# Mixture-of-experts stage: two load buffers for the raw weights, low parts made in their place, ScalarE's weight casts moved behind the gelus

## The diff under test

The raw weights get two buffers each, at the addresses of the two low parts: the subtraction writes its result over its input. A load now waits for the product that last read this buffer. ScalarE casts both weights at the end of its round. VectorE makes the first weights' low part in one instruction behind the x work, and the second weights' in quarters, between the quarters of the hidden split, for the tile of part(0) where it was part(1) at the end of the round.

```diff
-            w1, w2 = here("w1", [P, KD * HM]), here("w2", [P, HB * D])
-            w1_hi, w1_lo = here("w1_hi", [P, 2, KD * HM], F32R), here("w1_lo", [P, 2, KD * HM], F32R)
-            w2_hi, w2_lo = here("w2_hi", [P, 2, HB * D], F32R), here("w2_lo", [P, 2, HB * D], F32R)
+            def loaded_and_low(what, shape):
+
+                loaded = here(what, shape)
+                offset = nc.sbuf_base - 4 * shape[1] * shape[2]
+                return loaded, nc.alloc_sbuf_tensor_at("e_" + what + "_lo", shape, F32R, offset=offset)
+
+            w1_hi, w2_hi = here("w1_hi", [P, 2, KD * HM], F32R), here("w2_hi", [P, 2, HB * D], F32R)
+            w1, w1_lo = loaded_and_low("w1", [P, 2, KD * HM])
+            w2, w2_lo = loaded_and_low("w2", [P, 2, HB * D])
...
@@ SyncE
-                        wait(sp, w1_ready, 4 * m)
-                        sp.dma_start(w1[:], m_w1[one, :, :, :].rearrange("a p k n -> p (a k n)")).then_inc(w1_in, 16)
+                        wait(sp, hid, HB * (m - 1))
+                        sp.dma_start(w1[:, u, :], m_w1[one, :, :, :].rearrange("a p k n -> p (a k n)")).then_inc(w1_in[u], 16)
...
-                        wait(sp, w2_ready, m)
-                        sp.dma_start(w2[:], m_w2[one, :, :, :].rearrange("a p k n -> p (a k n)")).then_inc(w2_in, 16)
+                        wait(sp, made, 2 * (m - 1))
+                        sp.dma_start(w2[:, u, :], m_w2[one, :, :, :].rearrange("a p k n -> p (a k n)")).then_inc(w2_in[u], 16)
...
@@ TensorE
-                        pe.wait_ge(w1_ready, (m + 1) * 4)
+                        pe.wait_ge(w1_ready, m + 1)
...
-                        pe.wait_ge(w2_ready, m + 1)
+                        pe.wait_ge(w2_ready, (m + 1) * 4)
...
@@ VectorE, inside the loop over q, behind the hidden split of part(1)
-                        if part(2):
-                            m, u = part(2)
+                        if part(0):
+                            m, u = part(0)
                             if q == 0:
-                                dve.wait_ge(w1_hi_ready, m + 1)
-                            dve.tensor_tensor(w1_lo[:, u, of], w1[:, of], w1_hi[:, u, of], ALU.subtract).then_inc(w1_ready, 1)
+                                dve.wait_ge(w2_hi_ready, m + 1)
+                            dve.tensor_tensor(w2_lo[:, u, of], w2[:, u, of], w2_hi[:, u, of], ALU.subtract).then_inc(w2_ready, 1)
...
                         dve.tensor_tensor(xt_lo[:, u, :], xt[:], xt_hi[:, u, :], ALU.subtract).then_inc(x_ready, 1)
+                        dve.wait_ge(w1_hi_ready, m + 1)
+                        dve.tensor_tensor(w1_lo[:, u, :], w1[:, u, :], w1_hi[:, u, :], ALU.subtract).then_inc(w1_ready, 1)
...
-                    if part(1):
-                        m, u = part(1)
-                        dve.wait_ge(w2_hi_ready, m + 1)
-                        dve.tensor_tensor(w2_lo[:, u, :], w2[:], w2_hi[:, u, :], ALU.subtract).then_inc(w2_ready, 1)
...
@@ ScalarE, ahead of the gelus
-                    if part(2):
-                        m, u = part(2)
-                        act.wait_ge(w1_in, (m + 1) * 16)
-                        wait(act, hid, HB * (m - 1))
-                        act.copy(w1_hi[:, u, :], w1[:]).then_inc(w1_hi_ready, 1)
...
@@ ScalarE, behind the gelus and the store
+                    if part(2):
+                        m, u = part(2)
+                        act.wait_ge(w1_in[u], uses(m, u, 16) + 16)
+                        wait(act, hid, HB * (m - 1))
+                        act.copy(w1_hi[:, u, :], w1[:, u, :]).then_inc(w1_hi_ready, 1)
                     if part(1):
                         m, u = part(1)
-                        act.wait_ge(w2_in, (m + 1) * 16)
+                        act.wait_ge(w2_in[u], uses(m, u, 16) + 16)
                         wait(act, made, 2 * (m - 1))
-                        act.copy(w2_hi[:, u, :], w2[:]).then_inc(w2_hi_ready, 1)
+                        act.copy(w2_hi[:, u, :], w2[:, u, :]).then_inc(w2_hi_ready, 1)
```

More of the change, by code:

```diff
@@ L1672, in build @@
             params = sem("e_params")
-            w1_in, w1_hi_ready, w1_ready = sem("e_w1_in"), sem("e_w1_hi"), sem("e_w1_ready")
-            w2_in, w2_hi_ready, w2_ready = sem("e_w2_in"), sem("e_w2_hi"), sem("e_w2_ready")
+            w1_in, w2_in = [sem("e_w1_in0"), sem("e_w1_in1")], [sem("e_w2_in0"), sem("e_w2_in1")]
+            w1_hi_ready, w1_ready = sem("e_w1_hi"), sem("e_w1_ready")
+            w2_hi_ready, w2_ready = sem("e_w2_hi"), sem("e_w2_ready")
             turned, x_ready = sem("e_turned"), sem("e_x_ready")
```

## The program it belongs to

```python
def _L1_ffn_ref(x, Wr, br, ln_g, ln_b, W1, b1, W2, b2):      # TOP_K = 2, 8 experts, D = 256, H = 1024
    ...
    xe = xn[None, :, :] * ln_g[:, None, :] + ln_b[:, None, :]
    h = jax.nn.gelu(jnp.einsum('end,edh->enh', xe, W1) + b1[:, None, :], approximate=False)
    y = jnp.einsum('enh,ehd->end', h, W2) + b2[:, None, :]
    y_tok = jnp.transpose(y, (1, 0, 2))
    sel = jnp.take_along_axis(y_tok, top_idx[:, :, None], axis=1)
    out = (weights[:, :, None] * sel).sum(axis=1)
```

## The kernel as it stood

| | before |
|---|---|
| time, median of 3 | 4631.29 us (4630.85 to 4631.54) |
| profiled execution, its own time | 4636.03 us |
| span of its profile | 4633.8 us |
| TensorE, busy | 2893.0 us (62%) |
| VectorE, busy | 2510.3 us (54%) |
| ScalarE, busy | 920.2 us (20%) |
| GpSimd, busy | 2358.8 us (51%) |
| TensorE busy, from 3800 to 3900 us (expert stage) | 88.35 us of 100 |

### Profiler output for the unedited kernel

How to read it: one execution, slowest core, us unless ns; L and a number is a source line. 1 busy time by engine, 2 the same in 40 slices (tenths; PEclk the granted TensorE clock), 3 DMA queues, 4 the chain that set the end, 5 groups by cost and what they waited for, 6 DMA issues and landing times. The chain is left out here.

```text
span 4633.8 us, 52132 instructions
## 1 busy us (share of the span) xinstructions
PE 2893.0 (62%) x15369; PEld 2504.9 (54%) x15369; DVE 2510.3 (54%) x5920; ACT 920.2 (20%) x1788; POOL 2358.8 (51%) x2264
## 2 busy tenths in 40 slices
PE   6999544444544542689645655656554768888850
PEld 5888433343444431589534444444443668888850
DVE  5665444444444457641445555555556557777753
ACT  0010000000000000445300000000001156666630
POOL 2777666666666661535366666666662011221125
PEclk8555577777777775799867777777776689999985
DMA  2000223333333331000233333333333055555534
GB/s 95 12 28 25 72 85 89 90 89 89 91 90 88 89 86 30 1 0 0 87 92 91 91 90 90 90 89 90 90 90 56 33 175 182 182 184 186 186 131 129
DMA packets 166231, 414.86 MB, mean 90 GB/s; under 512 B 41453, under 2 KB 91112, under 8 KB 152352
## 3 DMA queue, kind: packets, MB, share of 16 engines
q0 software_dynamic: 93408, 245.69, 19.1%
q1 hardware_dynamic: 58500, 153.44, 9.6%
q10 hardware_dynamic: 14144, 13.63, 0.9%
HBM read 367.92 MB, written 44.70 MB: 89 GB/s over the span
## 5 line engine op out<-in xcount | busy, mean ns | idle before, releaser
L873 POOL DMA_INDIRECT g_got<-table,e_source x1664 | 1602.0, 963 | 900.0 <-issue 472.9
L900 DVE TENSOR_TENSOR AT<-AT,psum 128x256 f32 x1664 | 699.1, 420 | 1150.6 <-remote 747.5
L947 PE MATMUL psum<-g_got,g_route 128*128 128x256 f32 x3328 | 967.5, 448 | 92.5 <-DMA g_got<-table,e_source 70.4
L947 PEld LDWEIGHTS psum<-g_got,g_route 128*128 128x128 f32 x3328 | 746.2, 232 | 256.3 <-issue 122.6
L883 DVE TENSOR_SCALAR g_route<-columns,e_local,e_weight 128x128 f32<-128x128 f32 x1664 | 468.7, 358 | 50.2 <-DVE X L796 20.2
L698 PE MATMUL psum<-g_w,g_xt 128*128 128x256 f32 x208 | 104.5, 655 | 588.0 <-DVE node_stats L707 581.5
L766 PE MATMUL psum<-g_w,g_hidden 128*128 128x256 f32 x208 | 105.7, 662 | 486.4 <-ACT g_hidden L760 471.7
L698 PEld LDWEIGHTS psum<-g_w,g_xt 128*128 128x128 f32 x208 | 59.1, 313 | 617.4 <-DVE node_stats L707 601.2
L1735 POOL COPY e_nodes<-node_of 128x2 int32 (+1 forms) x52 | 23.9, 459 | 710.5 <-PE psum L1767 513.5
L573 PEld LDWEIGHTS psum<-value,to_row 125*128 125x128 f32 x1600 | 354.6, 336 | 49.9 <-issue 49.9
L573 PE MATMUL psum<-value,to_row 125*128 125x48 f32 x1600 | 348.2, 412 | 6.3 <-POOL value L335 6.2
(11 more groups left out here) (362 smaller groups left out, 5605.5 us busy)
## 6 DMA issues: line engine op xcount, KB each, us to landing
e_w<-in_m_w SPq DMA_DIRECT2D x104, 1024.0 KB, 4.9
g_got<-table,e_source POOLq DMA_INDIRECT x1664
slots_out<-e_y ACTq DMA_DIRECT2D x52, 256.0 KB
table<-xn SPq DMA_DIRECT2D x49, 128.0 KB, 1.7
table<-t_ring SPq DMA_DIRECT2D x7, 896.0 KB, 5.5
expert_table<-r_ring SPq DMA_DIRECT2D x7, 896.0 KB, 6.2
X<-in_x SPq DMA_DIRECT2D x1, 6144.0 KB
out<-X SPq DMA_DIRECT2D x6, 896.0 KB
```

The costliest lines, as they stand in the source:

```text
L873: pool.indirect_dma_start(got[:, u, j, :], None, rows, bass.IndirectOffsetOnAxis(ap=source[:, n * GB + j:n * GB + j + 1].bitcast(U32), axis=0)
L900: dve.tensor_tensor(to, to, sums_of(c), ALU.add).then_inc(added, 1)
L947: ins = pe.matmul(sums_of(c), route[:, u, j, :], got[:, u, j, :], start=True, stop=True)
```

## On the chip

The kernel now needs 0.92% more time.

| | before | after |
|---|---|---|
| time, median | 4631.74 us (10 runs, 4629.99 to 4636.95) | 4677.8 us (8 runs, 4658.35 to 4683.12) |
| span of the profiled execution | 4633.8 us | 4679.0 us |
| expert stage, first transposes to first fetch of the combining stage | 761.66 us | 811.74 us |
| mean round of the stage (from one cast of the second weights to the next, 51 rounds) | 14.19 us | 15.10 us |

The change made the kernel slower: ratio 1.0092, 95% interval 1.0078 to 1.0106. The stage alone is 50.1 us longer; 51 rounds x 0.914 us are 46.6 of them.

A forecast was written before the change was run, and what follows sets the result against it. TensorE's products plus the wait for the second weights' last low quarter were to bound a 14.35 us round: +2 us over 50 rounds, +3 for the last tile, about 2 back from earlier first loads, giving 4634 us, range 4612 to 4658.

The forecast's parts named there:

- The loop of load, cast, gelus and low part: Expert stage before: load 5.2, cast 1.9, gelus 5.5, VectorE 1.4, together 14.1 us a round; the change would break it.
- A new chain from the last gelu to the last low quarter: Expert stage after: TensorE waits for the second weights' last low quarter; 2.45 us, 2.6 with semaphores, 0.4 filled by transposes.
- The hidden product takes 5.76 us and the second 5.6 at the full clock: TensorE's two products in the expert stage; with the 2.6 us chain a new round takes 13.96 us.
- The clock costs 0.4 us a round, as before: Expert stage: granted clock 0.97 costs 0.4 us a round, expected again behind a 2.1 us pause, making rounds 14.35 us.
- A round before takes 14.3 us: Expert stage before: about 14.3 us a round, from 490 ScalarE instructions in 500 us at 14 a tile.
- VectorE's first low part ends about a microsecond ahead of the next hidden product: Expert stage: VectorE's own work, 2.28 us for the first low part among it, still ends before TensorE needs it.
- The last tile's low part, no longer ready, adds 3 us: End of the expert stage: the last tile's low part is no longer ready, which adds 3 us once.
- the sum of the new round: Expert stage: hidden product 5.76, chain 2.6 (0.4 filled by transposes), second product 5.6, clock 0.4: 14.35 us a round.

## Afterwards

### Why the prediction was wrong

The prediction said 4634 us, about the time of before; measured were 4677.8 us, clearly slower.

The main cause of the outcome is a new dependence in VectorE's order. The low part of the second weights was moved from the end of VectorE's round into the loop over gelu quarters of the next tile. There its last quarter starts only behind the last gelu, and TensorE, which takes its products in order, stands idle for it: 2.39 us a round, 123.1 us in all, where before it stood 85.9 us for late gelus. This makes the kernel slower in two ways. A round without a fall of TensorE's clock takes 14.43 us instead of 14.00, 22 us in 51 rounds. And the clock falls more often and at a higher price: 22 rounds are longer by 1.55 us each, 34 us, where before 14 were longer by 0.67 us, 9 us. Together these are 47 of the 50.1 us by which the expert stage is longer, counted in one profiled execution of each kernel. With 18 useless matmuls put into the pause the falls vanish and the kernel takes 4630.49 us, as before (ratio 1.0016).

With that low part alone put back to the end of the round the kernel took 4560.1 us, 1.4% less than before; with it only put ahead of the hidden split in each quarter, 4565.59 us. The rest of the change is therefore a gain, and the one reordering costs about 110 us against it (4677.8 less 4560.1 are 118; the ratios to the kernel before, which was run beside each, 1.0092 and 0.986, give 107; between the two profiles the stage is 113 us shorter).

Point by point:

- *The loop of load, cast, gelus and low part bounds the kernel before, and the change breaks it.* Right. The wait on the gelus, 85.9 us, went, and ScalarE no longer waits for a load but at the start.
- *A new chain from the last gelu to the last low quarter takes its place.* Right in kind, in the order foreseen, and its core (start of the gelu to end of the low quarter) was 2.45 us as predicted, from 4111.26 to 4113.71. The term was still too small: from the end of the last hidden matmul to TensorE's next product it is 2.83 us, not 2.6. The gelu starts 0.14 us behind the matmul, and TensorE 0.24 us behind VectorE; I had put 0.15 for both. The idle time is 2.39 us a round, not 2.1.
- *The hidden product takes 5.76 us and the second 5.6 at the full clock.* The first was right (5.8), the second too short: 5.85 us (4113.95 to 4119.80). Its 48 matmuls are 0.119 us apart at the upper clock, where 5.6 us wants 0.117, and the first behind the pause takes 0.22. With the chain, a round without a fall of the clock is 14.43 us and not 13.96: 0.47 us x 51 = 24 us.
- *The clock costs 0.4 us a round, as before.* Too small. Of 51 rounds 22 have 16 matmuls at the lower clock, 1.55 us each, 34 us or 0.67 us a round: 14 us more than predicted. The term was carried over from a kernel where TensorE had slack: before, falls made the rounds only 0.18 us longer in the mean (9 us in 51).
- *A round before takes 14.3 us.* It was 14.19 by the casts of all rounds; counting instructions in windows of 100 us was too coarse. 0.1 us x 51 = 5 us.
- *VectorE's first low part ends about a microsecond ahead of the next hidden product.* Right, with more room: it ended at 4118.01, and the product began at 4119.80.
- *The last tile's low part, no longer ready, adds 3 us.* Wrong: TensorE waited 2.9 us for it before, too, and 3.1 us after.

24, 14 and 5 us make 43, near the distance from 4634 to 4678 (44). That they meet so closely is partly luck: between the two profiles the stages outside the expert stage were 4.9 us shorter, and the ends of the stage 3.5 us longer where I had put 1. The failed step is the sum of the new round: the chain (2.6 for 2.83), the second product (5.6 for 5.85) and the clock (0.4 for 0.67) were each put too low, and each error was multiplied by 51 rounds. The mechanism was foreseen, an idle pause of TensorE for the low part behind the last gelu; what it does to the clock was not, as the cost was taken to stay that of before.

### What to carry to other kernels

When work is moved between the iterations of a software pipeline, check for each engine that takes its instructions in order what the moved piece now stands behind: a subtraction whose inputs had long been ready became the last link to TensorE because a split of the next tile stood ahead of it. Take work that the next product needs ahead of work that waits for the newest one. When a loop of 51 rounds is summed to a fraction of a per cent, take each term as a mean over many rounds, since 0.1 us a round was 5 us here, and let a longer idle pause of TensorE cost more than its length. A fall of its clock cost 0.67 us while loads and gelus set the round, and 1.55 us when TensorE's own chain did.

### What the runs showed of the hardware that was not expected

In the kernel after, the same pause of 2.39 us was followed by a stretch at the lower clock in 22 rounds and by none in 29; which rounds these are was not settled. The fall came late: in the round shown TensorE went on at 4128.42 at the upper clock and fell at 4129.47, a microsecond later. Filled with matmuls, the same pause brought no such round.

Shorter pauses fit in. In the last 49 rounds of the kernel before, 13 of 37 pauses of 1.7 to 2.3 us were followed by such a stretch, and none of 12 pauses of 0.62 to 1.19 us, though each of these 12 stood right behind a round with a stretch. Pauses of 0.84 to 1.0 us in every round (in the two kernels with the low part moved) brought none in the last 49 rounds, and a granted clock of 1.00 in the windows of the stage.
